# A deeper turn pipeline for the expert tiles of the last stretch

### What does this kernel compute?

```python
h = _layernorm(x) * (1 + cb) + sb            # x after attention
scores = jnp.einsum('btd,ed->bte', h, Wg)
topk_s, topk_i = jax.lax.top_k(scores, 2)
w = one_hot(topk_i) weighted by softmax(topk_s)
for e in range(E):                           # E = 8, D = 256, H = 176
    g = silu(h @ W1[e].T) * (h @ W2[e].T)
    y = y + w[..., e:e+1] * (g @ W3[e].T)
x = x + gb * y
```

### What was edited?

For the 46 late tiles the gated rows are turned three units after the tile's own turn instead of two, and the outputs come four units after it instead of three. The gated rows get three buffers instead of two. The output product contracts over all 128 partitions instead of 88; for that GpSimd first clears the upper 64 partitions of w3, and SyncE waits for this before it loads w3.

```diff
 DRAINED = [s > DRAIN for s in T_AT]
-G_AT = [s + 2 for s in T_AT]
-Y_AT = [s + 3 if late else s + 2 for s, late in zip(T_AT, DRAINED)]
+G_AT = [s + 3 if late else s + 2 for s, late in zip(T_AT, DRAINED)]
+Y_AT = [s + 4 if late else s + 2 for s, late in zip(T_AT, DRAINED)]
...
-        gated = sb("gated", [P, 2, HID])
+        gated = sb("gated", [P, 3, HID])
...
+            sp.wait_ge(w3_cleared, 1)
             for e in range(E):
...
             early_rstd(0)
+            rstd_out[0].wait(pool, 0)
+            pool.memset(w3[P // 2:P, :, :], 0.0).then_inc(w3_cleared, 1)
+            pool.wait_ge(w3_cleared, 1)
             pool.wait_ge(consts_loaded, 96)
...
-                if n >= 2:
-                    turned.wait(act, TURNS.index(G_AT[n - 2]))
-                act.activation(gated[:, n % 2, :], hidden_bank(n)[:, 0:HID], ACT.Tanh, scale=0.5).then_inc(tanh_out.sem, 1)
+                if n >= 3:
+                    turned.wait(act, TURNS.index(G_AT[n - 3]))
+                act.activation(gated[:, n % 3, :], hidden_bank(n)[:, 0:HID], ACT.Tanh, scale=0.5).then_inc(tanh_out.sem, 1)
...
-                    ins = pe.matmul(y[:, 0:D], turned_sb[0:HC, j % 2, 1, i * P:(i + 1) * P], w3[0:HC, i, bass.ds(at, D)],
+                    ins = pe.matmul(y[:, 0:D], turned_sb[:, j % 2, 1, i * P:(i + 1) * P], w3[:, i, bass.ds(at, D)],
                                     start=(i == 0), stop=(i == 1))
```

More of the change, by code:

```diff
@@ L351, in build @@
         w3_loaded = sem("w3_loaded")
+        w3_cleared = sem("w3_cleared")
         ident_ready = sem("ident_ready")
@@ L1148, in gate @@
             def gate(n):
-                g, h = gated[:, n % 2, :], hidden_bank(n)
+                g, h = gated[:, n % 3, :], hidden_bank(n)
                 tanh_out.wait(dve, n)
@@ L1456, in turn_tiles @@
                     for i in range(2):
-                        ins = pe.transpose(ps_x[0:HC, (2 + i) * P:(3 + i) * P], gated[:, n % 2, i * HC:(i + 1) * HC],
+                        ins = pe.transpose(ps_x[0:HC, (2 + i) * P:(3 + i) * P], gated[:, n % 3, i * HC:(i + 1) * HC],
                                            ident[:, :])
```

### What did one profiled run look like?

The page is one execution under the profiler, slowest core; times in us unless marked ns, Lnnn a source line. Parts: engine busy times, 40 slices in busy tenths (PEclk is TensorE's granted clock), DMA queues, the critical chain, the costliest instruction groups (busy, mean ns, idle before and its releaser), DMA issues.

```text
span 993.6 us, 20103 instructions
## 1 busy us (share of the span) xinstructions
PE 869.8 (88%) x6196; PEld 561.8 (57%) x6196; DVE 519.9 (52%) x2041; ACT 443.8 (45%) x1126; POOL 429.2 (43%) x758
## 2 busy tenths in 40 slices
PE   9897998999898998899989998999898878899881
PEld 8564555556555654556556655655565556566551
DVE  2465354454464456545774575456733526534664
ACT  3333544643453354346544654445345524344330
POOL 5503433443256245533663365335634803733321
PEclk9999899999998999899999998999899979889996
DMA  4600069101011011201120102110221322435786
GB/s 142 197 23 1 7 210 291 50 23 34 22 39 54 13 29 34 86 12 49 50 92 23 49 29 78 37 50 23 61 64 49 111 79 88 135 94 169 270 298 223
DMA packets 51943, 84.21 MB, mean 85 GB/s; under 512 B 8626, under 2 KB 34994, under 8 KB 51842
## 3 DMA queue, kind: packets, MB, share of 16 engines
q1 hardware_dynamic: 45026, 64.19, 21.0%
q0 software_dynamic: 6816, 18.75, 5.2%
HBM read 42.84 MB, written 39.81 MB: 83 GB/s over the span
## 4 chain that ended last, share of the span: by engine, by line
PE 63%; DVE 12%; issue 9%; POOL 8%; ACT 4%; DMA 3%; SPq 1%; POOLq 0%; DVEq 0%; ACTq 0%
PE ps_h L1293 9%; PE ps_m L1334 9%; PE ps_s L1356 8%; PE ps_s L1373 7%; PE ps_o L1384 4%; PE ps_h L1478 4%; PE ps_m L1344 3%; PE ps_m L1412 3%; PE ps_x L1496 3%; PE ps_s L1478 3%; POOL outputs L706 2%; DVE ps_s L987 2%; POOL h_sorted L699 2%; POOL by_sin L664 2%; PE ps_o L1496 1%
## 5 line engine op out<-in xcount | busy, mean ns | idle before, releaser
L987 DVE CUSTOM_DVE_ANT_0 ps_s<-ps_s,band 128x256 f32<-128x256 f32 (+1 forms) x512 | 191.6, 416 | 253.9 <-PE ps_s L1356 252.6
L825 ACT ACTIVATE probs<-ps_s 128x512 f32<-128x512 f32 (+1 forms) x256 | 136.9, 541 | 171.6 <-PE ps_s L1373 169.7
L638 POOL TENSOR_SCALAR_AFFINE_SELECT probs<-probs 128x512 f32<-128x512 f32 x128 | 84.9, 663 | 257.0 <-ACT probs L825 256.8
L1373 PE MATMUL ps_s<-q_t,k_t 32*128 32x256 f32 (+1 forms) x1024 | 174.4, 411 | 10.5 <-DVE row_max L987 10.4
L1356 PE MATMUL ps_s<-k_t,q_t 32*128 32x256 f32 (+1 forms) x1024 | 170.0, 409 | 1.9 <-ACT probs L825 0.9
L1293 PEld LDWEIGHTS ps_h<-ident 128*128 128x128 f32 x972 | 134.7, 205 | 24.9 <-issue 17.9
L1293 PE MATMUL ps_h<-ident 128*128 128x128 f32 x972 | 145.8, 292 | 1.9 <-POOLq L606 1.7
L706 POOL DMA_INDIRECT outputs<-y_tile,tile_to x78 | 81.6, 1046 | 106.0 <-ACT y_tile L872 78.5
L1373 PEld LDWEIGHTS ps_s<-q_t,k_t 32*128 32x128 f32 x1024 | 87.0, 190 | 40.6 <-DVE row_max L987 19.4
L1334 PE MATMUL ps_m<-wqkv,h_t 128*128 128x256 f32 (+1 forms) x244 | 96.3, 518 | 11.4 <-DVE weighted L960 5.6
L1384 PE MATMUL ps_o<-probs,v_pad 128*32 128x256 f32 (+1 forms) x1024 | 76.8, 372 | 18.0 <-POOL probs L641 18.0
(11 more groups left out here) (214 smaller groups left out, 1338.5 us busy)
## 6 DMA issues: line engine op xcount, KB each, us to landing
h_tile<-h_sorted SPq DMA_DIRECT2D x78, 130.0 KB, 2.3
h_sorted<-empty SPq DMA_DIRECT2D x8, 1040.0 KB, 9.9
x_early<-in_x SPq DMA_DIRECT2D x8, 512.0 KB, 3.8
x_sb<-in_x SPq DMA_DIRECT2D x8, 512.0 KB, 4.7
resids<-x_sb SPq DMA_DIRECT2D x8, 512.0 KB
q_t<-outputs SPq DMA_DIRECT2D x8, 512.0 KB, 6.1
k_t<-outputs SPq DMA_DIRECT2D x8, 512.0 KB, 6.6
h_sorted<-empty SPq DMA_DIRECT2D x1, 2990.0 KB, 10.9
```

The source lines that it names most:

```text
L638: pool.affine_select(out=seen[:, :, 0:P], in_=seen[:, :, 0:P], compare_op=ALU.is_ge, fill=0.0, base=0, pattern=[[0, A], [1, P]], channel_m ...
L825: act.activation(probs[:, (UNITS * row + unit) % PROBS, two, 0:nq], ps_s[:, :].rearrange("p (a c) -> p a c", a=A)[:, two, 0:nq], ACT.Exp). ...
L987: ins = dve.tensor_tensor_reduce(score[a][:, 0:nk], score[a][:, 0:nk], band[:, 2 * P - nk:2 * P], 1.0, -3e38, ALU.add, ALU.max, row_max[:, ...
L1373: pe.matmul(score[a][:, 0:nq], k_t[row % 2][at, g, j * P:(j + 1) * P], q_t[row % 2][at, g, j * P:j * P + nq], start=True, stop=True).then_ ...
```

### How long did it take before?

| what | before |
|---|---|
| median of 3 runs | 996.62 us (995.72 to 1004.28) |
| profiled execution | 995.32 us, span 993.6 us |
| TensorE / VectorE / ScalarE / GpSimd busy | 88% / 52% / 45% / 43% |
| granted clock over the span | 0.947 |
| DMA share of 905 to 935 us, 935 to 965 us | 0.79, 0.85 |
| TensorE busy in the same stretches | 24.59 of 30 us, 24.69 of 30 us |

### What was predicted before the run?

It took TensorE's stalls behind late gates in the last stretch as what could be saved, with DMA limiting this to half: -4.5 + 1.3, about -3 us, giving 993.3 us, range 987.0 to 998.5.

### What happened to the run time?

The kernel now needs 0.77% less time.

The kernel became a little faster: 991.39 us in the median of 20 runs, against 995.81 us of 20 runs of the kernel before, taken in turns. The ratio is 0.9923, 95% interval 0.9897 to 0.9949, that is 5 to 10 us.

What follows compares the result with a forecast made beforehand.

Steps and rivals of the forecast that it cites:

- I count half of it, 4 to 5 us: Last stretch, before 965 us: five TensorE stalls, each 1.9 us shorter, about 9 us at most; half counted, 4 to 5 us.
- the prediction's own rival: Last stretch: row loads, not gates, set the pace; the extra unit remains, no gain, 998 us; no separate chance given.
- Contracting over 128 rows instead of 88 should cost nothing: Output products: the columns that stream stay the same, so the added rows were taken to cost 0 us.
- the change acts only in the last stretch: Where attention is over and TensorE runs 46 expert tiles, one per unit; gains were expected only there, from about 905 us.
- One more output behind the last product: End of the kernel: a fourth output instead of a third follows the last product, with turn and copy, about 1.3 us.
- The clear fits into GpSimd's wait: Clearing half of w3 takes about 1.8 us for 2048 elements a partition, 3.6 for 4096, inside a 4.07 us wait.
- -3 us, 993.3 us: Whole kernel: -4.5 us from shorter stalls plus 1.3 us for the extra output, about -3 us, giving 993.3 us.
- a term of zero: Output products: contracting over 128 rows instead of 88 was entered as costing nothing.
- a term of 4.5 us: Last stretch: the saving counted for TensorE's shorter stalls behind late gates, entered in the sum as -4.5 us.

### Why the time came out in the range, and for another reason

**The main cause.** The change gained because its outputs, the products of the gated rows with W3, contract over 128 rows. That half alone, the schedule as before, gave a ratio of 0.9936 (0.9907 to 0.9965); the whole change beside it gave 0.9946 (0.9919 to 0.9972), the deeper pipeline alone 1.0003 (0.9974 to 1.0033). With the clear of w3 and its later loads kept, but 88 rows again, the ratio was 0.998 (0.9946 to 1.0014). The 128 rows make no product shorter: an undisturbed unit of the late tiles takes 2.65 us either way. They raise TensorE's granted clock: 0.953 in the mean of the runs with them alone, against 0.940 for the kernel before on the same chip; where the rows were taken back and the clear kept, it was 0.943 against 0.941. Over the 60 runs of the six variants from which the ratios are taken, a run with 0.01 more clock was about 7.3 us shorter. A difference of 0.004 need not bring a gain: the deeper pipeline alone had 0.944 against 0.940 and gained nothing that could be measured.

The profiled executions know two levels, 0.5 and 1.0 of the clock (1.2 and 2.4 GHz); four warm-up products take 1.06 us at the one and 0.61 at the other. The Trainium skill, "TensorE: Matmul & The Clock Gate", section "What's actually happening", has two states of 1.2 and 2.4 GHz, and has it that activity releases the throttle and that the hardware looks at how busy TensorE has been. The trace agrees with the two levels. How long TensorE was occupied does not settle the level in these executions: around one 88-row output, at 604 us, the clock fell in the kernel before, after four microseconds with 2.92 us busy. With the same 2.92 us ahead of it this output kept the full clock in the kernel with 128 rows, but also in two of three other executions with 88 rows. So this single fall cannot be laid to the rows; that the rows raise the clock rests on the means over the runs. How the chip weighs rows was not measured.

**The steps of the prediction.**

- *"I count half of it, 4 to 5 us", for five stalls of TensorE behind gates that come late (a gate is the step in which VectorE finishes a tile's gated rows), each 1.9 us shorter.* This failed. The single stall went as said: the turn (the transposes ahead of a tile's products) and the output no longer wait, and the product starts 0.24 us behind the end of the gate, where it was 2.04 us. But in the stretch of the five stalls, from the 31st to the 46th of the 46 late tiles, TensorE stood idle for 10.7 us before and still for 9.3 us with the deeper pipeline alone (9.0 us with the whole change): 1.4 to 1.7 us saved. Ahead of that stretch an output came to wait 5.4 us, until 870.5 us, for ScalarE to empty its bank, as the y_tile buffers wait behind their stores; all such waits from 860 us on grew from 1.9 to 6.2 us. All waits of TensorE there were 15.2 us before, 17.8 us with the deeper pipeline alone, 17.5 us with the whole change. This fits the prediction's own rival, that the loads which VectorE waits for set the pace and TensorE only meets the next late load sooner: VectorE's waits for rows and gate rows were 29.7 us before and 29.4 us with the deeper pipeline alone. The prediction also overlooked that the units of these loads are reckoned from those of the outputs and so move a unit later with them.
- *"Contracting over 128 rows instead of 88 should cost nothing, as the columns that stream stay the same."* True of the cost, wrong in what it left out: it read the term from the length of one product and took the granted clock as given. By the runs this was the whole gain, and about half of the rise in clock came from the 32 early tiles (0.946 with the rows in these alone and 0.947 with the rows in the 46 late ones alone, against 0.941), while the prediction held that the change acts only in the last stretch.
- *One more output behind the last product: 1.3 us.* Right in kind, 1.7 us (5.36 to 7.07 us from the last hidden product to the last output); to the end of the span it is 2.5 us (2.0 with depth alone). The profile of the deeper pipeline alone has 3.5 us less between first and last late product, but not by fewer waits: TensorE was idle there for 18.5 us before and 21.0 us with it, and busy for 145.2 and 139.2 us with the same products. From the 15th to the 29th of them the mean clock was 0.85 before and 0.93 with it, in one execution each; the timed runs show no such gain.
- *The clear fits into GpSimd's wait.* Right: 3.51 us, and the next step starts 0.08 us earlier than before.
- *-3 us, 993.3 us.* The time, 991.39 us, lies in the range, with the gain (5 to 10 us by the ratio) larger than forecast. That was luck: it was met by a term of zero that was not zero beside a term of 4.5 us that was close to it.

What stays open: whether the early tiles gain more time than the late ones (ratios of 0.9942 and 0.9971, each alone; the intervals overlap), and what about a product of 128 rows keeps the clock up. That the gain in time comes by way of the clock rests on the means and on the 7.3 us per 0.01; no run set the clock with the rows unchanged.

### What carries over to other kernels?

Read TensorE's granted clock as a quantity that a change can move. Here the padding of a product from 88 to 128 rows, with zeros in one operand, cost no time in the undisturbed unit (2.65 us either way), so it is worth a try elsewhere; the mean clock over many runs shows the effect better than one trace. It was tried in this one kernel only. Before counting a removed wait as gain, ask which transfer paces the stretch, add up all waits of the engine after the change, and see whether the sum fell or only moved. When a change bundles two edits, time them apart: here the one that looked like a detail carried the measured gain.

### What was not expected of the hardware?

The granted clock fell to its lower level in a stretch in which TensorE was occupied all the time (604 to 608 us: busy 4.00 of 4.00 us, clock 0.55), after four microseconds with 2.92 us busy; in two other executions with the same busy times at this output, also of 88 rows, it stayed at 1.00. Making 78 outputs 128 rows deep instead of 88, with zeros in the added rows of w3, raised the mean granted clock of the whole program from 0.940 to 0.953; doing it for 32 or for 46 of them raised it from 0.941 to 0.946 or 0.947.
